# Row scores of the second attention layer in two runs of six heads and a late one of four, with the transposed maxima of the first layer between the halves of the output projection

**Trace summary.** The page is one execution under the profiler, slowest core; times in us unless marked ns, Lnnn a source line. Parts: engine busy times, 40 slices in busy tenths (PEclk is TensorE's granted clock), DMA queues, the critical chain, the costliest instruction groups (busy, mean ns, idle before and its releaser), DMA issues.

```text
span 1501.5 us, 50115 instructions
## 1 busy us (share of the span) xinstructions
PE 1460.3 (97%) x20292; PEld 1036.6 (69%) x20292; DVE 1067.0 (71%) x2787; ACT 1082.4 (72%) x2437; POOL 927.7 (62%) x1036
## 2 busy tenths in 40 slices
PE   4799999999999999999999999999999999999997
PEld 2477667777667777667777667777667777667765
DVE  8777777677777677777677777677777677777643
ACT  4577777777777777777777777777777777777773
POOL 4376666666666666666666666666666666666643
PEclk8799999999999999999999999999999999999999
DMA  6542444443345443454443454443344443454422
GB/s 162 132 82 65 77 94 89 79 85 69 74 94 89 79 85 68 74 94 89 79 84 68 76 94 88 79 85 68 75 94 89 79 85 68 73 94 88 67 51 41
DMA packets 226599, 124.01 MB, mean 83 GB/s; under 512 B 141450, under 2 KB 225538, under 8 KB 226370
## 3 DMA queue, kind: packets, MB, share of 16 engines
q1 hardware_dynamic: 226370, 120.81, 42.8%
HBM read 21.32 MB, written 3.67 MB: 17 GB/s over the span
## 4 chain that ended last, share of the span: by engine, by line
PE 93%; DVE 2%; SPq 2%; ACT 1%; DMA 1%; issue 1%; POOL 0%; POOLq 0%; ACTq 0%
PE proj L554 17%; PE proj L540 16%; PE ops L650 12%; PE proj L677 6%; PE sps L624 6%; PE sps L619 6%; PE ops L643 6%; PE proj L566 5%; PE sps L625 5%; PE mps L488 3%; PE mps L582 2%; PE proj L505 2%; PE mps L595 2%; PE sps L595 1%; PE proj L662 1%; PE ops L505 1%
## 5 line engine op out<-in xcount | busy, mean ns | idle before, releaser
L1367 POOL TENSOR_TENSOR KA<-k,KA 64x375 f16<-64x375 f32 x512 | 467.8, 914 | 214.5 <-ACT k L883 187.0
L940 ACT ACTIVATE prob<-sps 128x448 f32<-128x448 f32 (+1 forms) x768 | 396.1, 548 | 69.5 <-PE sps L619 38.1
L882 ACT ACTIVATE KA<-proj 64x375 f16<-64x375 f32 x512 | 244.0, 477 | 148.9 <-PE proj L540 145.4
L1145 DVE TENSOR_REDUCE mx<-mps 112x1 f32<-112x375 f32 x512 | 255.8, 541 | 112.9 <-PE mps L595 66.2
L1145 DVE TENSOR_REDUCE mx<-sps 112x1 f32<-112x375 f32 x448 | 222.6, 538 | 19.8 <-PE sps L595 19.8
L650 PE MATMUL ops<-V,prob 128*64 128x65 f32 (+3 forms) x6144 | 199.8, 221 | 0.0
L650 PEld LDWEIGHTS ops<-V,prob 128*64 128x64 f32 (+3 forms) x6144 | 186.5, 130 | 13.8 <-issue 6.3
L624 PE MATMUL sps<-qA,KA 128*128 128x112 f16 x1536 | 191.5, 213 | 3.2 <-DMA qB<-mT 1.8
L625 PE MATMUL sps<-qB,KB 128*128 128x112 f16 x1536 | 190.5, 213 | 0.0
L624 PEld LDWEIGHTS sps<-qA,KA 128*128 128x128 f16 x1536 | 146.1, 97 | 38.4 <-issue 13.4
L540 PE MATMUL proj<-ctxh,wh 128*128 128x375 f16 x512 | 166.6, 325 | 0.5 <-ACT k L883 0.5
(11 more groups left out here) (131 smaller groups left out, 3029.5 us busy)
## 6 DMA issues: line engine op xcount, KB each, us to landing
KB<-KA SPq DMA_DIRECT2D x64, 384.0 KB, 5.6
qA<-qh SPq DMA_DIRECT2D x128, 112.0 KB, 2.5
K<-kh SPq DMA_DIRECT2D x64, 192.0 KB, 5.1
ctx<-in_ctxT SPq DMA_DIRECT2D x32, 375.0 KB, 5.6
q<-qh SPq DMA_DIRECT2D x64, 112.0 KB, 3.0
KR<-kh SPq DMA_DIRECT2D x128, 48.0 KB, 2.0
K<-kl SPq DMA_DIRECT2D x32, 192.0 KB, 5.4
x<-in_x SPq DMA_DIRECT2D x32, 112.0 KB, 2.2
```

Source lines behind the costliest of these rows:

```text
L882: nc.scalar.activation(KA[r, 2 * t + half, 0:S], bank[r, 0:S], ACT.Copy)
L940: nc.scalar.activation(prob[0:rows, u % NPROB, :], sps[0:rows, u % 2, 0:G], ACT.Exp, scale=SCALE1 if layer else SCALE0).then_inc(exp_done[ ...
L1145: nc.vector.tensor_reduce(mx[layer][0:T, at:at + 1], bank, AX.X, ALU.max).then_inc(max_done[layer], 1)
L1367: nc.gpsimd.tensor_tensor(out, a, hi, ALU.subtract).then_inc(done, 1)
```

**Starting point.**

| | us |
|---|---|
| median of 3 runs | 1504.85 (1504.78 to 1505.01) |
| profiled execution, its own time | 1503.33 |
| span of the profiled execution | 1501.5 |
| TensorE matmul busy | 1460.3 (97%) |
| TensorE weight load busy | 1036.6 (69%) |
| ScalarE busy | 1082.4 (72%) |
| VectorE busy | 1067.0 (71%) |
| GpSimd busy | 927.7 (62%) |

**Reference program.**

```python
def layer0(x, context):                       # D_MODEL 256, 16 heads of 16
    xn = layer_norm(x, ln_gamma, ln_beta)
    q = xn @ bit_quant(Wq).T + bq
    k = context @ bit_quant(Wk).T + bk
    v = context @ bit_quant(Wv).T + bv        # each split into 16 heads
    scores = jnp.einsum('bqhd,bkhd->bhqk', q, k) * SCALE
    probs = jax.nn.softmax(scores, axis=-1)
    out = jnp.einsum('bhqk,bkhd->bqhd', probs, v).reshape(B, T, C)
    return x + (out @ bit_quant(Wo).T + bo)

def layer1(h, kv):                            # 16 heads of 64
    var = jnp.mean(jnp.square(h), axis=-1, keepdims=True)
    normed = h * jax.lax.rsqrt(var + EPS) * norm_w
    q, k, v = split_heads(normed @ wq), split_heads(kv @ wk), split_heads(kv @ wv)
    attn = jax.nn.softmax(jnp.einsum('bhqd,bhkd->bhqk', q, k), axis=-1)
    ctx = jnp.einsum('bhqk,bhkd->bhqd', attn, v)     # heads side by side again
    return h + ctx @ wo

return layer1(layer0(x, ctx_1024), ctx_1024)
```

**Modification.** Layer 1's rows of heads 0 to 11 were made in three runs of four over the banks of `mps` and `sps`; the changed kernel makes them in two runs of six over six banks (`mps`, `sps`, `ops`, and for the second run `sps`, `mps`, `ops`). Heads 12 to 15 stay a late run of four in `ops` and `mps`. The transposition of layer 0's maxima moves from ahead of the output projection to between its halves, and ScalarE's copy of it from ahead of key tile 6 to behind it. VectorE takes six maxima, then the second residual, then six. The second run stands behind the second half of the projection and ahead of key tile 7. The waits follow.

```diff
--- before.py
+++ after.py
@@ -251,7 +251,6 @@
 
         N_KEY_CONST_DMA = 4 + 2
         N_CONST_DMA = 8 + 4 + 1 + 1
-        ROWS1 = tuple(range(8)) + (10, 11, 8, 9) + tuple(range(12, H))
 
         block = ctx.enter_context(nc.Block())
 
@@ -282,9 +281,8 @@
 
         def row_bank1(h):
 
-            if h < 12:
-                return row_bank(h % 4)
-            return ops[0:T, h - 12, 0:S] if h < 14 else mps[0:T, h - 14, 0:S]
+            banks = ((mps, sps, ops), (sps, mps, ops), (ops, mps))[h // 6]
+            return banks[h % 6 // 2][0:T, h % 2, 0:S]
 
         def heads1(g):
 
@@ -588,8 +586,11 @@
                 taken(pe, f"K1.{max(heads) // 2}", b)
                 if min(heads) > 0:
                     pe.wait_ge(max_done[1], b * H + min(heads))
-                elif b < LAST:
-                    pe.wait_ge(max_done[0], (b + 1) * H + H)
+                else:
+                    weighed(b + 1)
+                    if b < LAST:
+                        pe.wait_ge(max_done[0], (b + 1) * H + H)
+                        taken(pe, "V0.2", b + 1)
                 for h in heads:
                     r = slice(64 * (h % 2), 64 * (h % 2) + 64)
                     pe.matmul(row_bank1(h), qh1[r, h // 8, h % 8 // 2, :], KA[r, h, 0:S],
@@ -603,7 +604,8 @@
             def transpose_max0(b):
 
                 pe.wait_ge(max_done[0], b * H + H)
-                weighed(b)
+                if b > 0:
+                    pe.wait_ge(max_done[1], b * H - H + 5)
                 pe.transpose(ops[0:H, 0, 0:T], mx[0][0:T, :], ident[0:T, 0:T]).then_inc(max0_turned, 1)
 
             def scores(layer, u, b, after0=False):
@@ -808,23 +810,24 @@
                     rows0(3, m)
                     value_tile1(1, n, parity)
                     key_tile1(5, n, parity)
-                    rows1(range(0, 4), n)
+                    rows1(range(0, 6), n)
                     key_tile1(6, n, parity)
+                    if b is not None:
+                        project_out1(0, b)
                     if m is not None:
                         transpose_max0(m)
                     if b is not None:
-                        project_out1(0, b)
-                    rows1(range(4, 8), n)
-                    if b is not None:
                         project_out1(1, b)
+                    if m is not None:
+                        pe.wait_ge(max0_read, m + 1)
+                    rows1(range(6, 12), n)
                     key_tile1(7, n, parity)
-                    rows1(ROWS1[8:12], n)
                     value_tile1(2, n, parity)
                     if m is not None:
                         pe.wait_ge(q0_in, m * 48 + 48)
                         pe.wait_ge(k0_in, m * 48 + 48)
                         pe.wait_ge(mrow_in[0], m * 16 + 16)
-                        pe.wait_ge(max_done[1], n * H + 10)
+                        pe.wait_ge(max_done[1], n * H + 8)
                         scores(0, 0, m)
                         scores(0, 1, m)
 
@@ -1027,9 +1030,9 @@
                     key_tile(1, 4, 1.0, 0.0, n)
                     values1(1, n)
                     key_tile(1, 5, 1.0, 0.0, n)
+                    key_tile(1, 6, 1.0, 0.0, n)
                     if m is not None:
                         row_max0(m)
-                    key_tile(1, 6, 1.0, 0.0, n)
                     key_tile(1, 7, 1.0, 0.0, n)
                     if m is not None:
                         exp(0, 0, m)
@@ -1138,8 +1141,7 @@
 
                 dve.wait_ge(max_full[layer], b * H + i + 1)
                 if layer:
-                    at = ROWS1[i]
-                    bank = row_bank1(at)
+                    at, bank = i, row_bank1(i)
                 else:
                     at, bank = 4 * (i % 4) + i // 4, row_bank(i % 4)
                 nc.vector.tensor_reduce(mx[layer][0:T, at:at + 1], bank, AX.X, ALU.max).then_inc(max_done[layer], 1)
@@ -1319,10 +1321,10 @@
                     maxima(0, range(8, 12), m)
                     queries1_hi(1, n)
                     maxima(0, range(12, H), m)
-                    maxima(1, range(8), n)
+                    maxima(1, range(6), n)
                     if b is not None:
                         second_residual(b, 1 - parity)
-                    maxima(1, range(8, 12), n)
+                    maxima(1, range(6, 12), n)
 
 
             dve.wait_ge(key_const_in, 16 * N_KEY_CONST_DMA)
```

**Outcome.** Change in run time: -0.56%.

| | before | after |
|---|---|---|
| median, us | 1504.93 (1504.78 to 1505.17, 4 runs) | 1496.17 (1495.40 to 1497.38, 4 runs) |
| span of the profiled execution, us | 1501.5 | 1495.6 |

The changed kernel is faster by 8.8 us; the ratio is 0.9944, with a 95% interval of 0.9933 to 0.9956. The profiled execution of the changed kernel is the slowest of its four, so steps of the pipeline are compared and not spans. In what follows a run of rows is a group of consecutive row-packed matmuls of layer 1 (a run of four heads is two pairs, a run of six is three), and a step is one batch of the pipeline.

A forecast was written before the change was run, and what follows sets the result against it. The prediction took TensorE, busy for 97% of the span, as the bound. Removing one entry into row-packed matmuls and one exit saves about 0.2 us in each of 31 batches, 6 us: 1498.5 us, range 1495.0 to 1502.5.

The forecast's parts named there:

- The step on removing one run: Layer 1's rows on TensorE: two runs of six cost 1.44 to 1.52 us against 1.68, 0.16 to 0.24 us less.
- The step on the output projection: It may start up to 0.05 us earlier, but its bank is freed when ScalarE's copy ends.
- The step that nothing else takes over: ScalarE's last key copy ends about when the first exponential starts; VectorE finishes twelve maxima before the late run wants them.
- The forecast for VectorE: VectorE finishes the twelve maxima near 798.8, as before, and the late run wants them near 799.4.
- The feared net loss of 0.2 us a step: Late VectorE or ScalarE makes late rows or first exponentials wait 0.4 us a batch: 1511 us; chance of slower 0.06.
- The place of the transposition: Moving the transposition of layer 0's maxima on TensorE only moves its 0.1 us.

**Why the prediction was right, and where its sizes were off.**

**The main cause.** The kernel got 8.8 us faster (1504.93 to 1496.17 us) because TensorE, which bounds it, goes into the row-packed matmuls of layer 1 (a pair of heads on its two halves) and back to full matmuls three times in a step, one step for each batch, instead of four. Each time costs about 0.25 us beside the packed matmuls themselves. A step got 0.28 us shorter, 45.06 to 44.78 us: 0.26 us come from the run that is gone, 0.06 us from a hole ahead of the output projection that the longer first run fills, and 0.04 us are lost again to a wait for ScalarE. With its second run of six cut in two, so with one run more and the same matmuls, the changed kernel got 6.5 us slower (1502.72 us, 0.21 us a step), and the two runs of six with the transposition in its old place (and `ops` filled first) took 1494.40 us against 1504.74 us, which is all of the gain and somewhat more. The kernel before paid for this at both ends of each run, as the timelines of its matmuls and of its weight loads show (start us, us, instruction, idle before):

```profile
790.34 0.32 PE L540 MATMUL proj<-ctxl,wh 128*128 128x375 f16 x1
790.50 0.32 PE L540 MATMUL proj<-ctxh,wl 128*128 128x375 f16 x1
...
791.21 0.33 PE L540 MATMUL proj<-ctxh,wh 128*128 128x375 f16 x1
```

```profile
790.75 0.13 PEld L595 LDWEIGHTS mps<-KA,qh 64*112 64x112 f16 x2 [0.31 <-issue]
...
791.21 0.10 PEld L540 LDWEIGHTS proj<-ctxh,wh 128*128 128x128 f16 x1 [0.28 <-issue]
```

Here two full matmuls with two pairs of rows between them start 0.71 us apart (790.50 to 791.21). Full matmuls follow each other in 0.16 us (790.34 to 790.50), so the two pairs cost 0.55 us where their own streaming is 2 x 0.16. The rest, about 0.23 us, is fixed: no weight is loaded for 0.31 us ahead of the run and for 0.28 us behind it, while nothing that the profile shows is waited for. The tests of semaphores at the head of a group do not explain it. Two weight loads of the changed kernel, the first of its first run and the first of the value tile behind key tile 7:

```profile
788.07 0.12 PEld L596 LDWEIGHTS mps<-KA,qh 64*112 64x112 f16 x2 [0.31 <-issue]
...
793.98 0.10 PEld L552 LDWEIGHTS proj<-wh,ctxh 128*128 128x128 f16 x1
```

This run tests six semaphores where the first run of the kernel before tested three, and the pause ahead of it is the same 0.31 us. The value tile tests one, as the key tile behind a run does, but it stands between full matmuls: its weights are loaded without a pause and it starts 0.16 us behind the matmul ahead (793.98 to 794.14). The Trainium skill, page TensorEngine Tiling (Array Packing), section Key Properties, says that changing the tiling mode drains TensorE. The traces agree in that the price comes once for each run and not once for each pair; no run here separates a drain from what else a change of mode may take.

**The step on removing one run** was right in kind and a little small. It took 0.16 to 0.24 us a step for the rows and 0.2 us for the sum, 6 us in all against the 8.8 us measured. The rows gave 0.26 us: three runs took 0.45 + 0.45 + 0.46 us and two take 0.61 + 0.62 us, which is 0.13 us, and their neighbours, the output projection and key tile 7, got 0.05 and 0.08 us shorter. It had let the third pair of a run cost up to 0.20 us; it costs 0.16 us. It had also read the price behind a run from the key tile only, 0.10 us, while the removed run had the projection behind it, whose first matmul takes 0.16 us there instead of 0.11.

**The step on the output projection** said that it might start up to 0.05 us earlier, and the forecast took TensorE to run from one group straight into the next. It did not start earlier, and TensorE did not run straight through: the projection starts 1.62 us behind the first run of rows in both kernels, since its bank is free only when ScalarE has copied key tile 5 out. What changed is what fills these 1.62 us. In the kernel before, the first run, key tile 6 and the transposition left a hole of about 0.10 us (the projection follows the transposition by 0.20 us, and by 0.10 us where it waits for nothing); in the changed kernel the third pair fills the place of the transposition and 0.06 us of the hole. These 0.06 us stood in no term of the forecast. The move itself did not make the gain. With the move alone the kernel took 1507.43 us, 2.7 us more than before, as the place that the transposition left stayed empty.

**The step that nothing else takes over** held. Steps of 44.78 us against 45.06 us carry the whole difference. Counted from the start of the first run of rows, ScalarE's last key copy of the step ended at 7.50 us before and 7.73 us after, where the forecast had about 7.8. So the 0.59 us for which ScalarE had stood idle ahead of the first exponential are used up, the exponential follows its copy without a gap, and the next value tile waits 0.04 us for the bank. The forecast for VectorE had it done with the twelve maxima "as before", at about 8.0 us on the same scale. That misread the trace of the kernel before, where the last maximum ends at 8.24 us; in the changed kernel it ends at 7.74 us, half a microsecond earlier, as the third run is gone. The late run starts at 8.54 us, so VectorE had 0.80 us to spare where it had 0.58. The feared net loss of 0.2 us a step did not come.

**The place of the transposition** was taken for neutral, and it is not. The transposition writes into a bank of `ops`, and must wait for the maximum of the rows that stand in it. With the banks of the changed kernel and the transposition in its old place TensorE waited 1.2 us in each step and the kernel took 1535.75 us. With `ops` filled first, so that its maximum came first, the old place cost 0.10 us and was the better one: a step of 44.70 us against 44.78 us. Between the halves of the projection it also costs 0.10 us, but there the projection comes before it, and its first weight load waits for ScalarE. The two places were compared in different sets of runs (1494.40 us, highest 1494.83, against 1496.17 us, lowest 1495.40).

**What to carry to other kernels.**

Where TensorE is the bound, count how often it goes between packed and full matmuls, not only how many matmuls there are: here one run costs about 0.25 us of TensorE beside its own streaming, of which 0.21 us reached the time, and PSUM banks that are free at the time buy longer runs. Before moving an instruction out of a busy engine's stream, look at what the next instruction waits for; if it waits for another engine anyway, the hole stays and the moved work is paid again. When something else has to write into one of the banks of a run soon behind it, fill that bank first in the run: that kept the old place of the transposition open, and there it was cheaper.

**What the runs showed of the hardware.**

A wait of TensorE that is not yet met costs more than the wait. The groups of weight loads of the output projection (from 400 to 1300 us; count, busy us, mean ns, idle us before) in the kernel before, the changed one, the kernel before with only the transposition moved, and the changed one with the transposition in its old place and `ops` filled first:

```profile
L677 PEld LDWEIGHTS proj<-wh,oT1s 128*112 128x112 f16 x320 | 38.9, 130 | 10.8 <-issue 5.6 <-ACT k L883 5.3
```

```profile
L679 PEld LDWEIGHTS proj<-wh,oT1s 128*112 128x112 f16 x320 | 39.0, 130 | 5.4 <-ACT k L886 5.2
```

```profile
L677 PEld LDWEIGHTS proj<-wh,oT1s 128*112 128x112 f16 x320 | 38.9, 130 | 13.9 <-ACT k L883 8.3 <-issue 5.6
```

```profile
L679 PEld LDWEIGHTS proj<-wh,oT1s 128*112 128x112 f16 x320 | 38.5, 129 | 2.1
```

In these 20 steps the loads wait 5.3, 5.2 and 8.3 us for ScalarE's copy, and in the last kernel not at all. The 5.6 us of "issue" in the first and third are the exits from the run of rows that stood between the projection's halves, 0.28 us each. In the changed kernel ScalarE ends its copy at 789.64 in one step, and the load starts at 789.69, with the first matmul together with it; the next starts 0.16 us later, where the others follow in 0.11 us. In the last kernel, where the copy has ended before, the load runs under the transposition ahead and the first distance is 0.11 us as well (788.12 to 788.23). The Trainium skill, page TensorE: Matmul & The Clock Gate, section Step-by-step: what each phase is for, says that the array's weight loads can be pulled ahead of matmuls in flight. The traces agree for loads with nothing to wait for, which start one matmul early (789.85 for the matmul at 789.96), and show that a bank which another engine frees late takes this away for one matmul.
